# Products of probabilities and values issued in pairs of units instead of one unit at a time

## What was changed

Products are taken from the trail two units at a time, after every second unit of scores, so that the two bursts stand back to back. The evacuation of bank 7 by ScalarE is placed one unit later in both halves. Matmuls, buffers and banks are the same.

```diff
@@ ScalarE, attention
-                        if u == LAG + 3:
+                        if u == LAG + 4:
                             evacuate(b, g, 0)
-                        if u == LAG - 1 and g:
+                        if u == LAG and g:
                             evacuate(b, g - 1, 1)
@@ TensorE, attention
                         trail.append((g, u))
-                        if len(trail) > LAG:
+                        if len(trail) == LAG + 2:
+                            products(b, *trail.pop(0))
                             products(b, *trail.pop(0))
                 for g, u in trail:
                     products(b, g, u)
```

## What the kernel has to compute

```python
scores = jnp.einsum('bhid,bhjd->bhij', Q, K) / scale
QJ = jnp.einsum('bhid,hde->bhie', jnp.tanh(Q), J_attn)
scores = scores + lambda_attn * jnp.einsum('bhie,bhje->bhij', QJ, jnp.tanh(K))
scores = jnp.where(causal, -jnp.inf, scores)
probs = jax.nn.softmax(scores, axis=-1)
out = jnp.einsum('bhij,bhjd->bhid', probs, V)
...
x = x + ga * attention(layernorm(x) * (1 + ca) + sa)
x = x + gb * experts(layernorm(x) * (1 + cb) + sb)
```

## The kernel as it stood

| what | value |
|---|---|
| time, median of 3 | 881.23 us |
| the profiled execution's own time, its span | 877.76 us, 876.1 us |
| mean granted TensorE clock, share of full | 0.898 |
| TensorE busy, matmuls | 701.2 us (80%) |
| VectorE busy | 624.4 us (71%) |
| ScalarE busy | 432.6 us (49%) |
| chain that ended last | PE 50%, DVE 20%, DMA 10%, issue 10% |

### Profiler output for the unedited kernel

One profiled execution on the slowest core, in us unless ns is written; L12 is line 12 of the kernel. 1 busy time (PEld: TensorE's weight loads), 2 busy tenths in 40 slices (PEclk: granted clock), 3 DMA queues, 4 the chain that ended last, 5 costly groups with the idle time before them and its releaser, 6 DMA issues.

```text
span 876.1 us, 17466 instructions
## 1 busy us (share of the span) xinstructions
PE 701.2 (80%) x5049; PEld 348.4 (40%) x5050; DVE 624.4 (71%) x1482; ACT 432.6 (49%) x1046; POOL 228.1 (26%) x195
## 2 busy tenths in 40 slices
PE   3507898999998997988899889999979862388893
PEld 1202333334333342433333333433423462377783
DVE  7798787877888778786877788778782157255562
ACT  0200255776665846465566437567555700255551
POOL 8310008700006800140491022100011304243332
PEclk9855698999999999899999799999997955599997
DMA  5099302356451456145133806514500211633330
GB/s 157 5 225 173 58 13 70 102 100 119 71 107 39 135 117 116 44 136 99 36 108 104 171 2 133 123 30 125 158 13 26 97 43 45 172 88 95 100 96 8
DMA packets 48368, 80.17 MB, mean 92 GB/s; under 512 B 8524, under 2 KB 22670, under 8 KB 48284
## 3 DMA queue, kind: packets, MB, share of 16 engines
q1 hardware_dynamic: 41392, 60.60, 31.7%
q0 software_dynamic: 6208, 17.85, 6.5%
q10 hardware_dynamic: 684, 0.69, 0.2%
HBM read 45.15 MB, written 31.74 MB: 88 GB/s over the span
## 4 chain that ended last, share of the span: by engine, by line
PE 50%; DVE 20%; DMA 10%; issue 10%; SPq 3%; ACT 3%; POOL 1%; DVEq 1%; POOLq 0%; ACTq 0%
PE PS L846 13%; PE PS L870 13%; PE PS L825 12%; DVE PS L1272 4%; DMA out_dram<-arenaA 3%; DVE arenaB L976 3%; DVE block_max L1279 3%; SPq L347 2%; PE PS L874 2%; PE PS L933 2%; DMA arenaB<-r_den 2%; DMA arenaA<-mrow 2%; PE PS L765 1%; DVE arenaA L976 1%; ACT arenaA L668 1%
## 5 line engine op out<-in xcount | busy, mean ns | idle before, releaser
L668 ACT ACTIVATE arenaA<-PS 128x512 f32<-128x512 f32 (+3 forms) x768 | 331.6, 495 | 275.4 <-PE PS L874 216.1
L1272 DVE CUSTOM_DVE_ANT_0 PS<-PS,mask 128x1024 f32<-128x1024 f32 (+3 forms) x256 | 261.1, 1036 | 64.3 <-PE PS L825 56.8
L825 PE MATMUL PS<-arenaA 96*128 96x512 bf16 (+3 forms) x768 | 206.9, 348 | 58.7 <-DMA Vs<-arenaB 29.6
L870 PE MATMUL PS<-arenaA 99*128 99x512 bf16 (+3 forms) x768 | 224.0, 339 | 12.5 <-DMA arenaA<-mrow 4.8
L846 PE MATMUL PS<-arenaA,Vs 128*9 128x512 f32 (+3 forms) x1536 | 163.0, 501 | 0.0
L870 PEld LDWEIGHTS PS<-arenaA 99*128 99x128 bf16 x768 | 73.7, 99 | 202.5 <-ACT arenaA L668 123.9
L825 PEld LDWEIGHTS PS<-arenaA 96*128 96x128 bf16 x768 | 66.9, 101 | 136.3 <-DVE maxima L1272 46.9
L1279 DVE TENSOR_REDUCE block_max<-PS 128x8 f32<-128x1024 f32 (+1 forms) x96 | 100.3, 1045 | 25.9 <-PE PS L830 24.6
L874 PE MATMUL PS<-after,identb 128*128 128x128 bf16 x512 | 106.4, 225 | 0.0
L508 POOL TENSOR_TENSOR arenaB<-arenaB 128x1024 f32<-128x1024 f32 x13 | 27.9, 2143 | 221.5 <-ACT arenaB L617 221.4
L705 ACT ACTIVATE arenaA<-PS,arenaA 128x128 f32<-128x128 f32 x160 | 45.7, 368 | 47.1 <-PE PS L933 47.1
(11 more groups left out here) (178 smaller groups left out, 684.2 us busy)
## 6 DMA issues: line engine op xcount, KB each, us to landing
arenaA<-k_parts SPq DMA_DIRECT2D x96, 128.0 KB, 7.3
o_raw<-OT SPq DMA_DIRECT2D x32, 256.0 KB, 2.2
arenaA<-by_expert SPq DMA_DIRECT2D x40, 192.5 KB, 2.4
arenaA<-q_parts SPq DMA_DIRECT2D x16, 384.0 KB, 4.9
q_parts<-arenaB POOLq DMA_DIRECT2D x18, 256.0 KB, 3.7
k_parts<-arenaB POOLq DMA_DIRECT2D x18, 256.0 KB, 3.7
arenaA<-q_parts SPq DMA_DIRECT2D x16, 256.0 KB, 5.5
Vs<-arenaB SPq DMA_DIRECT2D x16, 144.0 KB, 8.9
```

Of the source, the lines that this page charges most:

```text
L668: a.activation(PT[:, u % EB, h, off:HALF], PS[:, 4 + n % SB_, off:HALF], ACT.Exp).then_inc(exp_ok, 1)
L825: last = mm(PS[:, place + c0 // HALF, at:at + c1 - c0], SQ(g, h)[0:KROWS, t * P:(t + 1) * P], SK(g, h)[0:KROWS, c0:c1], start=(at == 0), s ...
L870: last = mm(bank[:, off:HALF], SK(g, h)[0:MROWS, kb * P:(kb + 1) * P], SQ(g, h)[0:MROWS, qc * HALF + off:(qc + 1) * HALF], start=True, sto ...
L1272: v.tensor_tensor_reduce(out=src, in0=src, in1=mask[:, S - n:S], scale=1.0, scalar=-3e38, op0=ALU.add, op1=ALU.max, accum_out=maxima[:, pl ...
```

## A guess before measuring

The prediction took TensorE's own instruction stream as the bound, with VectorE second. Of 21 us saved, 5 go to existing waits and 4.5 to new ones, leaving 11.5 us net: 870 us, within 852 to 887.

## Measured

The kernel now needs 1.6% more time.

With the products in pairs the kernel takes 892.54 us (median of 10 runs, 889.69 to 895.94), before 878.5 us (median of 10, the three runs of the table above among them). The ratio is 1.0155, 95% interval 1.0133 to 1.0178: 14 us slower.

A forecast was written before the change was run, and what follows sets the result against it.

The forecast's parts named there:

- What bounds the stretch: Attention stretch: TensorE's own instruction stream sets the time, busy 538 of 590 us; VectorE, at 451 us, comes second.
- What is saved: TensorE's switches between score or maxima matmuls and products: about 94 merges at 0.23 us give 21 us, all on the path.
- New waits: TensorE waiting for ScalarE and VectorE around double bursts: existing waits swallow a quarter of the gain, new ones cost 4 to 5 us.
- The strongest way to the other side: ScalarE or VectorE runs dry each double burst; TensorE waits 0.35 us in 96 pairs, 34 against 21 us: 894 us; slower, 0.19.

## Looking back

### Why the prediction was wrong

**What bounds the stretch: half right.** The prediction took TensorE as the bound, busy 538 of 590 us, with VectorE second. With exponentials over half of the columns and single products the attention stretch, first score matmul to last, took 584.4 us instead of 588.3, at a granted clock of 0.94 instead of 0.96, so ScalarE held TensorE back only a little before. (The kernel's time stayed at 878.8 us: that run also had an added GpSimd fill in the setup, and its first score matmul came at 106.0 instead of 100.2 us.) Halving the columns of VectorE's maxima on top took the kernel from 878.8 to 842.3 us: VectorE was tied to TensorE more closely than a busy share of 77% says. Most of that gain came in the groups that carry projections and output steps.

**What is saved: right in its size, a little too high.** The forecast was 0.10 us on going into a product burst and 0.13 us on coming out, 21 us for 94 merges. A group is 12 units of scores, now issued in 6 pairs. In five of the 16 groups, called undisturbed here as they carry no projections or output steps and ran at the full granted clock, a merge saves 0.098 and 0.106 us, 1.22 us a group, 19.5 us in 16. Over the whole stretch switches and bursts together fell by about 16 us, from 174 to 158. The Trainium skill, TensorEngine Tiling (Array Packing), section Key Properties, says that changing the tiling mode drains TensorE. The products, four heads side by side on 9 columns each, are column-tiled work between full-width score matmuls, and a cost at each switch agrees with that; the trace shows the cost, not its cause.

**New waits: this step failed.** The prediction let existing waits swallow a quarter of the gain and put new ones at 4 to 5 us, as ScalarE was busy 61%, called slack enough, and VectorE 77%. In the undisturbed groups the losses ahead of score matmuls rose from 0.36 to 1.98 us a group and ahead of maxima and mask matmuls from 1.55 to 2.38. That is 2.45 us a group, 0.41 us a pair of units, 39 us in 16 groups. The main cause of the 14 us is this: with the products in double bursts TensorE no longer alternates evenly between scores and products, and ScalarE and VectorE, which must empty the three PSUM banks of scores and the four of maxima, can't follow. In a double burst of up to 1.84 us both engines run dry (idle 1.55 and 1.57 us in one of them), and in the two score units behind it, now without a product between them, TensorE waits for their banks. Busy shares averaged over the stretch couldn't show it.

**Which engine.** ScalarE, which the prediction had dismissed, is the larger part. With exponentials over half of the columns, pairing costs 2.7 us instead of 14 (878.8 to 881.6 us), so about 11 us hang on ScalarE's time. With the maxima halved too the penalty is gone (842.3 to 839.8 us), but the forecast gain isn't there either. These shares don't add up like separate costs: the 11 us contain what the evacuations cost, as those stand on ScalarE too.

**The evacuations were left out.** The prediction said nothing of their move. Put back to their earlier place, with the products still in pairs, the kernel takes 888.5 instead of 892.5 us. In the undisturbed groups this is the larger part of the loss: a group takes 31.76 us with the later evacuations, 30.97 with the earlier ones and 30.53 before the change. In the later place 0.6 us of ScalarE stands between the exponentials of a pair, just when TensorE is about to wait for them; in the earlier one it stands right behind the burst, when ScalarE has no scores yet.

**The strongest way to the other side was the true one, in the main.** It had a consumer dry in each double burst and TensorE waiting 0.35 us a pair, for 894 us. It was 0.41 us a pair in the undisturbed groups, and 892.5 us. That the two times lie so close is partly luck: 0.41 us in 96 pairs less the 19.5 us saved would be 20 us, not 14, and a part of the wait was the evacuations'. What this rival missed is that burst length isn't needed: with only the narrow units paired (256 and 128 columns), no burst longer than a single full one, the saved 0.45 us a group were lost again (30.54 against 30.53 us a group, 880.4 against 878.7 us for the kernel), since products had also been the filler between two score units.

**What stays open.** The share of the groups that carry projections and output steps was read only from totals and not isolated (losses ahead of all matmuls that are neither scores, maxima nor products, 17.7 to 22.2 us). They didn't behave alike: three of them got 0.6 to 0.9 us shorter, and one went from 46.3 to 51.9 us while its mean granted clock fell from 0.95 to 0.85, so a part of the total hangs on the clock there. Pairs with the earlier evacuations and faster consumers weren't run; with both consumers relieved 0.78 us a group were still lost behind the evacuations, an estimated 12 us in 16 groups, so whether pairing can gain is not settled. That more banks would smooth the longer period was not tried. Nor was it tried to move the maxima matmuls to places that suit the paired order, which could keep more of the saved switches.

### What to carry to other kernels

When one engine alternates between feeding consumers and work of its own, the own work is the time in which the consumers catch up. Before batching it, compare the longest burst with the work that their buffers hold, and the feeding phase behind it with their speed when they start empty; busy shares over a stretch don't answer that. Here batching a switch that costs 0.2 us lost 0.4 us a pair in waits. Deeper buffers are the obvious remedy, but no run here varied them. And when the order of one engine's work changes, look anew at each small task of the others that was placed by the old order: here a task of 0.6 us twice a group, each one unit too late, was 4 us of the kernel.

### What the runs showed of the hardware

- Switching between score and product matmuls costs TensorE about 0.10 us on each side, 0.2 us a round trip, at the full granted clock (a merge of two bursts saves 0.098 and 0.106 us). Two full product units back to back take 1.84 us to the next score matmul, two apart 2 x 0.98 us.
- Cutting ScalarE's busy time by 29% (369.5 to 261.8 us in the stretch) shortened the attention stretch by 3.9 us, while halving the columns of VectorE's maxima on top shortened it by 33 us and the kernel by 36 us, in a kernel whose TensorE was 91% busy. A part of the 33 us is clock: in the profiled executions TensorE spent 57 us of the stretch at the lower of its two clock levels (1.2 instead of 2.4 GHz) in the first case and 33 us in the second.
